# Transposes of the probabilities interleaved with the score products in a gated cross-attention block

### What is the reference?

```python
q_hk  = (layernorm(x) @ Wq.T).reshape(32, 112, 16, 128)
q_r   = rope(q_hk absorbed by w_kc_q) @ W_qr          # per head, 64 wide
k_r   = rope(ctx) @ W_kr
attn  = softmax(q_r @ k_r.T)                          # 112 x 375 per head and batch
ctx_c = attn @ rope(ctx)
x     = x + tanh(g_xattn) * ((ctx_c @ w_kc_kv.T).reshape(32, 112, 2048) @ Wo.T)
h     = gelu(bitlinear(layernorm(x), w1))
out   = x + tanh(g_ffn) * bitlinear(h, w2)
```

### What does the change do?

In each slot the three transposes of tile m-4 no longer stand in a row behind the third score product of tile m. One of them now follows each of the three score products. The two waits of the transposes stand ahead of the first one, and so between the first and the second score product. The last four tiles, which have no scores beside them, are turned in a row as before.

```diff
             nc.tensor.matmul(score_out(m), c_high, k_high, start=True, stop=False)
+            if m >= LAG:
+                turn_probs(m - LAG, 0)
             nc.tensor.matmul(score_out(m), c_high, k_low, start=False, stop=False)
+            if m >= LAG:
+                turn_probs(m - LAG, 1)
             nc.tensor.matmul(score_out(m), c_low, k_high, start=False, stop=True).then_inc(scored, 1)
-
-        def turn_probs(m):
-            pe.wait_ge(scaled, m + 1)
-            if m >= 2:
-                pe.wait_ge(p_low, m - 1)
-            for j in range(LJ):
-                mm = nc.tensor.transpose(probs_out(m)[:, j, :], probs[:, m % PR, j * LP:(j + 1) * LP], ident[:, :])
-            mm.then_inc(p_turned, 1)
+            if m >= LAG:
+                turn_probs(m - LAG, 2)
+
+        def turn_probs(m, j):
+            if j == 0:
+                pe.wait_ge(scaled, m + 1)
+                if m >= 2:
+                    pe.wait_ge(p_low, m - 1)
+            mm = nc.tensor.transpose(probs_out(m)[:, j, :], probs[:, m % PR, j * LP:(j + 1) * LP], ident[:, :])
+            if j == LJ - 1:
+                mm.then_inc(p_turned, 1)
...
             if m < NM:
                 score(m)
-            if LAG <= m < NM + LAG:
-                turn_probs(m - LAG)
+            if NM <= m < NM + LAG:
+                for j in range(LJ):
+                    turn_probs(m - LAG, j)
```

### What does the profiler show before the change?

The page is one execution under the profiler, slowest core; times in us unless marked ns, Lnnn a source line. Parts: engine busy times, 40 slices in busy tenths (PEclk is TensorE's granted clock), DMA queues, the critical chain, the costliest instruction groups (busy, mean ns, idle before and its releaser), DMA issues. The chain is left out here.

```text
span 2037.6 us, 31736 instructions
## 1 busy us (share of the span) xinstructions
PE 1962.4 (96%) x9955; PEld 1521.1 (75%) x9955; DVE 1584.2 (78%) x3337; ACT 1040.9 (51%) x2387; POOL 1556.9 (76%) x1304
## 2 busy tenths in 40 slices
PE   5999999999999999899999999999999999969998
PEld 5667667777777677579989999899998888853443
DVE  6987888888887777687777777777777767649997
ACT  3343222222222222476666666676666656539996
POOL 3446777777776665599989998899899888736886
PEclk9999999999999999899999999999999999989999
DMA  4211333333321210344222212221222122126776
GB/s 131 73 59 60 104 90 91 90 90 91 90 69 58 81 43 37 119 117 142 56 67 63 68 46 68 63 66 48 73 58 68 50 65 55 34 78 132 174 165 140
DMA packets 241848, 166.60 MB, mean 82 GB/s; under 512 B 185339, under 2 KB 216469, under 8 KB 240789
## 3 DMA queue, kind: packets, MB, share of 16 engines
q1 hardware_dynamic: 241684, 164.59, 30.0%
HBM read 93.75 MB, written 48.24 MB: 70 GB/s over the span
## 5 line engine op out<-in xcount | busy, mean ns | idle before, releaser
L455 POOL TENSOR_TENSOR rope<-rope,rope_sin 128x448 f32<-128x448 f32 x384 | 447.1, 1180 | 269.8 <-DVE rope_sin L703 205.5
L998 POOL TENSOR_SCALAR probs<-probs,r_sum 128x375 f32<-128x375 f32 x448 | 560.7, 1257 | 102.9 <-DVE r_sum L1199 102.4
L1193 DVE TENSOR_REDUCE neg_max<-bank 128x1 f32<-128x375 f32 x448 | 243.1, 543 | 174.6 <-PE bank L1034 171.1
L1122 ACT ACTIVATE probs<-bank,neg_max 128x375 f32<-128x375 f32 x448 | 260.2, 581 | 115.0 <-DVE neg_max L1193 114.6
L1130 ACT CAST pT<-bank 125x384 fp32r<-125x384 f32 x448 | 215.5, 481 | 156.0 <-PE bank L1041 150.9
L1203 DVE TENSOR_TENSOR pT<-bank,pT 125x384 fp32r<-125x384 f32 x448 | 245.3, 548 | 53.2 <-ACT pT L1130 52.5
L700 DVE TENSOR_TENSOR rope<-bank,cos_q_sb 128x448 f32<-128x448 f32 x384 | 236.4, 616 | 57.9 <-PE bank L463 57.4
L1041 PE MATMUL bank<-ident,probs 128*125 128x128 f32 x1344 | 221.4, 274 | 6.7 <-DVE pT L1203 5.3
L581 ACT CAST q_high<-bank 128x448 fp32r<-128x448 f32 x128 | 68.0, 531 | 310.9 <-PE bank L463 310.7
L1041 PEld LDWEIGHTS bank<-ident,probs 128*125 128x125 f32 x1344 | 207.4, 186 | 15.4 <-issue 14.7
L461 PE MATMUL bank<-xT,WqT 128*128 128x448 f32 x512 | 197.0, 385 | 11.2 <-DVE xT L649 7.0
(11 more groups left out here) (126 smaller groups left out, 4486.5 us busy)
## 6 DMA issues: line engine op xcount, KB each, us to landing
absorbed_scratch<-absorbed SPq DMA_DIRECT2D x128, 224.0 KB, 2.1
s_then_weights_then_keys<-absorbed_scratch SPq DMA_DIRECT2D x128, 224.0 KB, 3.8
s_then_weights_then_keys<-in_L_ffn_w SPq DMA_DIRECT2D x8, 1024.0 KB, 6.3
s_then_weights_then_keys<-in_x SPq DMA_DIRECT2D x32, 224.0 KB, 2.6
wo_then_x_rows<-in_x SPq DMA_DIRECT2D x28, 256.0 KB, 4.6
x_scratch<-wo_then_x_rows SPq DMA_DIRECT2D x28, 256.0 KB, 2.1
x_in<-x_scratch SPq DMA_DIRECT2D x28, 256.0 KB, 3.1
out<-out_rows SPq DMA_DIRECT2D x28, 256.0 KB, 2.4
```

The lines of the kernel that those rows point to most:

```text
L455: nc.gpsimd.tensor_tensor(rope[:, v % RS, j, :], rope[:, v % RS, j, :], rope_sin[:, j, :], ALU.add).then_inc(summed, 1)
L998: nc.gpsimd.tensor_scalar(probs[:, m % PR, :], probs[:, m % PR, :], r_sum[:, 1, m % LAG:m % LAG + 1], None, ALU.mult).then_inc(scaled, 1)
L1122: nc.scalar.activation(probs[:, m % PR, :], score_in(m), ACT.Exp, bias=neg_max[:, m % LAG:m % LAG + 1], accum_out=r_sum[:, 0, m % LAG:m % ...
L1193: nc.vector.tensor_reduce(neg_max[:, m % LAG:m % LAG + 1], score_in(m), AX.X, ALU.max, negate=True).then_inc(maxed, 1)
```

### How long did it take before?

| | |
|---|---|
| median of 3 runs | 2047.75 us (2045.34 to 2050.44) |
| the profiled execution | 2039.87 us, span 2037.6 us |
| busy over the span | PE 1962.4, PEld 1521.1, DVE 1584.2, ACT 1040.9, POOL 1556.9 us |
| 1300 to 1400 us, inside the attention | PE 99.32, PEld 90.41, DVE 76.30, ACT 67.64, POOL 93.05 us of 100; granted clock 1.00 |

### Did it help?

The kernel now needs 0.92% more time.

The changed kernel takes 2065.89 us (2065.07 to 2067.93) against 2047.01 us of the kernel before on the same chip: a ratio of 1.0092, 95% interval 1.0076 to 1.0108, 19 us slower. The time lies above the forecast range.

A forecast was written before the change was run, and what follows sets the result against it. It took TensorE to bound the attention stage. Own work 0, copy waits 5.3 us longer and some 2 us from joining slots, against a little regained, gave 4 us more: 2052 us, range 2042 to 2064 us.

The forecast's parts named there:

- TensorE's own work does not change: Attention slots on TensorE: 3 x 0.17 + 3 x 0.11 us for score products and transposes in both kernels, a change of 0.
- The wait for the copy: Transposes' wait for VectorE's copy two tiles back: stands 0.33 us earlier, so its 16 short waits become 5.3 us longer.
- some 2 us: Attention slots whose margin for VectorE's copy was under 0.33 us: they join the waits and may add this much.
- a little regained in the slots behind: Slots behind those that wait for VectorE's copy: they win back a little of the added wait, no size given.
- Four slots of slack: Scores in attention slots: finished two transposes, 0.22 us, later, but with four slots to spare before the transposes need them.
- The strongest way to the other side: Score product's load behind a transpose: partly hidden, 0.02 us at two places of 444 slots, 18 us less, 2030 us.

### Why the prediction missed

The main cause: the change moved the transposes' wait for VectorE's copy of an earlier tile ahead of two score products that used to run while the copy finished, and it made the scores, with which VectorE's work of a slot begins, end two transposes later. In the last 89 slots of the attention both fall on 25 slots that had no margin, and this stretch became 14.35 us longer, of the 20.25 us by which the whole attention did; timed, the kernels are 18.9 us apart. With the wait alone moved and the products in the old order, the kernel was 8.6 us slower; with the scores alone reported later, 8.0 us slower. With a third PSUM bank in both kernels, so that the copy has one tile more time, interleaving cost 3.02 us in that stretch instead of 14.35 us, and 8.3 us in all instead of 18.9 us.

Point by point:

- **TensorE's own work does not change: right, to under 0.01 us a slot.** The forecast counted the weight loads that a short transpose leaves exposed and found as many in either order. A transpose with a score product measured 0.28 us, the sum of its two parts before. The slots that wait for nothing are up to 0.008 us longer, about 1.7 us in 328 slots, which the forecast put at 0.
- **The wait for the copy was recognised, and mis-sized: this is the first step that failed.** The forecast took the 16 waits of the old trace with 0.33 us more each, 5.3 us, and "some 2 us" for slots whose margin was under 0.33 us. Its sum of 4 us takes 3.3 us off these 7.3 us again, for "a little regained in the slots behind", with no row behind it. Measured with the wait alone moved, the term is 8.6 us: in the last stretch 25 slots lost 0.35 us each in the median, and nothing was regained there. Three slots outside it, which lost as much, did regain it. The old trace had it: 11 of the 16 waits lay in that stretch, none over 0.2 us, 1.9 us together. The starts show more than this list: in all 25 slots the transposes began 0.14 to 0.15 us behind the end of the copy. Short waits that come in a row belonged here to a place with no margin, and the whole shift was lost there. Spread over the attention, they looked like rare events.
- **"Four slots of slack" for the later scores: wrong, and the second step that failed.** The forecast put this term at nothing; measured alone it is 8.0 us. The slack holds for the path from the score through the maximum, the exponential and the division to the transposes of the same tile: in those 25 slots of the changed kernel the division was done 0.48 us or more ahead of the first transpose. But VectorE takes its work in order, and the row maximum stands ahead of the copy of an earlier tile, for which the transposes wait two tiles on. Scores that are reported later hold up that copy: with this alone the last stretch took 5.58 us longer, by 0.22 us a slot. GpSimd's order passes the delay on too: the low part of a new query chunk was done 0.21 to 0.22 us later, and the first score product that reads it then waited for it in all 23 such slots between tiles 30 and 358, where 6 had.
- **The strongest way to the other side, a hidden load behind the transposes, did not come.** The load behind a transpose is spaced by 0.11 us in both orders.
- **What is left.** Tiles 30 to 358 take 4.43 us longer. With the scores alone reported later they take 2.94 us longer, with the wait alone moved 0.08 us, and the 1.41 us that remain are near the 1.7 us of the slots that wait for nothing. Why those are up to 0.008 us longer was not followed. The 1.47 us of the first 30 tiles are not told from the differences between executions: the same instructions took 62.05 us there in one execution and 63.22 us in another.

The Trainium skill, page "TensorE: Matmul & The Clock Gate", section "The mechanism", says that products keep the order of the program in start and end. The stalled slot agrees: the first score product starts at 1703.52 us, the waiting transpose at 1704.65 us, and the second score product, which had all that it needed, behind it at 1704.75 us.

### What carries over to other kernels?

Where an engine takes its work in order, as TensorE did here, the place of a wait is a cost of its own: what stands behind it can't fill the time until it is met (0.35 us in each of 25 slots, in the median), so keep work that is ready ahead of it. When work is spread between other products, ask for each neighbour whose report it delays, and follow that report through the whole order of the engine that gets it, not only along its own tile. Size a shifted wait in the stretch where the slots run in bursts, by the number of slots with a margin below the shift, and not from the sum of the waits over a long stage. Read that margin from the distance between the end of what is waited for and the start that it releases: a list of waits left 14 of 25 of them out here.

### What did the runs show that was not expected?

The kernel before had more to lose to the wait for VectorE's copy than its list of waits named. From 500 to 1850 us the list gave it 5.3 us, 1.9 us of them in the last stretch, and yet a third PSUM bank alone took 9.0 us off the time, nearly all of it there (202.42 to 193.51 us). In the stalled slot before the change, the third score product starts at 1702.82 us and the transposes 0.41 us later, where 0.17 us is the pace: the delay is 0.24 us, and the timeline names no releaser on that line. In all 25 slots of this kind the distance is 0.41 to 0.52 us.
